# A transformer block's tail: transposes of the hidden rows by DMA, rounding on ScalarE, rows quantised before their deviation is known

### What does this kernel compute?

```python
x = x + xattn(layernorm(x), ctx, ctx, mask, ...)
x = x + retention(layernorm(x), Wq, Wk, Wv, Wg, bg, Wo, bo, gamma, beta)
x = x + ffn(layernorm(x), W1, b1, W2, b2)

def bitlinear(x, W, b):     # ffn: bitlinear(gelu(bitlinear(y, W1, b1)), W2, b2)
    w_scale = clip(mean(abs(W)), 1e-5, None)
    Wq = clip(round(W / w_scale), -1, 1) * w_scale
    x_scale = clip(max(abs(x), axis=-1), 1e-5, None)
    xq = clip(round(x * (127 / x_scale)), -128, 127) * (x_scale / 127)
    return einsum('bnd,hd->bnh', xq, Wq) + b
```

### Which lines change?

The kernel after differs in five ways.

1. The hidden rows of tiles 0 to 5 are turned by two transposing DMAs for each tile, issued by SP straight from `hq` into `hqT`, in place of PE's `turn_hidden` and ACT's `keep_hidden`. Only tiles 6 and 7 keep the way over PE. `feed_down(5)` is split: its first half goes into `tail(7)`. The ending is rearranged around that (other banks, other order; tile 7's first half is rounded by DVE, its second by ACT; DVE copies the second turned half).
2. The first of the two rounding steps of the hidden rows (multiply by the scale, add ROUND) goes from DVE to ACT (`round_hidden`). DVE keeps the limit step (`limit_hidden`), which stands behind `measure_tokens` now.
3. `quantise_tokens` subtracts the mean only, takes the largest magnitude of that, and multiplies by 1/deviation in the scale factors, so that the row-wide steps ahead of the factors don't need POOL's result. There is one more small operation.
4. POOL adds b2 to x (`add_second_bias`), right behind `add_bias`; `add_forward` becomes a single operation.
5. SP waits for w_xq to land before it loads the last four tiles of x.

```diff
--- before.py
+++ after.py
             load_weight(1)
             load_weight(0)
+            staged_ready(sp, 0)
             load_tokens(2)
...
+
+            def turn_hidden(t):
+
+                if later(t):
+                    sp.wait_ge(ffn_projected, t)
+                for half in range(2):
+                    sp.wait_ge(h_ready, 2 * t + 1 + half)
+                    sp.dma_start_transpose(hqT[:, half * FC // 2:(half + 1) * FC // 2, :],
+                                           hq[:, half * FF // 2:(half + 1) * FF // 2]).then_inc(hT_landed[half], 16)
+
+            def store(t):
                 sp.wait_ge(out_ready, t + 1)
                 sp.dma_start(out[bass.ds(t * P, P), :], X[:, bass.ds(t, 1), :].rearrange("p t d -> p (t d)")).then_inc(stored, 16)
+
+            for t in range(TURNED):
+                turn_hidden(t)
+                if t:
+                    store(t - 1)
+            with sp.Fori(TURNED - 1, T) as t:
+                store(t)
             sp.wait_ge(stored, 16 * T)
...
@@ -577,7 +594,13 @@
             def feed_down(t, chunks=range(FC), to=7):
                 for f in chunks:
                     if f % (FC // 2) == 0:
-                        pe.wait_ge(hT_kept, 2 * t + 1 + f // (FC // 2))
+                        if isinstance(t, int) and t >= TURNED:
+                            if t == T - 1 and f:
+                                pe.wait_ge(hT_kept_late, 1)
+                            else:
+                                pe.wait_ge(hT_kept, 2 * (t - TURNED) + 1 + f // (FC // 2))
+                        else:
+                            pe.wait_ge(hT_landed[f // (FC // 2)], 16 * t + 16)
                     last = pe.matmul(bank[to][:, :], hqT[:, f, :], w2q[:, f, :], start=(f == 0), stop=(f == FC - 1))
                 if chunks[-1] == FC - 1:
...
@@ -594,22 +617,25 @@
                 if back:
                     project_gated(t - 1, 4, down)
                 turn_queries_keys(t)
-                if down and more:
-                    turn_hidden(t - 2)
                 project_tokens(t, 3, down)
                 retention_scores(t, down, more)
-                if down and more:
-                    feed_down(t - 2)
+                if down:
+                    feed_down(t - 2, range(FC) if more else range(FC // 2))
                 if more:
                     turn_tokens(t + 1)
                 if back:
                     turn_quantised(t - 1)
                 retain(t)
-                if back:
-                    feed_up(t - 1, (0, 1))
-                turn_retained(t, 0 if not down else t - 1 if more else t - 2)
-                if back:
-                    feed_up(t - 1, (2, 3))
+                if more:
+                    if back:
+                        feed_up(t - 1, (0, 1))
+                    turn_retained(t, t - 1 if down else 0)
+                    if back:
+                        feed_up(t - 1, (2, 3))
+                else:
+                    feed_up(t - 1, (0,))
+                    turn_retained(t, 0, 1)
+                    feed_up(t - 1, (1, 2, 3))
             turn_tokens(0)
...
             tail(T - 1, more=False)
-            pe.wait_ge(h_biased, 4 * (T - 2) + 2)
-            turn_hidden(T - 3)
-            pe.wait_ge(r_scaled, T)
-            feed_down(T - 3, range(FC // 2))
             turn_gated(T - 1)
             feed_down(T - 3, range(FC // 2, FC))
-            project_gated(T - 1, 1, False)
+            project_gated(T - 1, 0, False)
             turn_hidden(T - 2)
             feed_down(T - 2, range(FC // 2), 2)
             turn_quantised(T - 1)
-            feed_down(T - 2, range(FC // 2, 3 * FC // 4), 2)
             pe.wait_ge(h_biased, 4 * (T - 1))
+            pe.wait_ge(hT_kept, 2)
             feed_up(T - 1, range(4))
-            feed_down(T - 2, range(3 * FC // 4, FC), 2)
+            feed_down(T - 2, range(FC // 2, FC), 2)
             turn_hidden(T - 1)
-            pe.wait_ge(ffn_biased, T - 2)
...
+            def round_hidden(t, half, scales=h_quant):
+                act.wait_ge(h_step, 4 * t + 4)
+                part = h_sb[:, half * FF // 2:(half + 1) * FF // 2]
+                act.activation(part, part, ACT.Identity, bias=rounding[:, :], scale=scales[:, 2:3]).then_inc(h_rounded, 1)
...
                     gated_high(t - 1)
+                if down:
+                    round_hidden(t - 2, 0)
+                    round_hidden(t - 2, 1)
                 keep_projected(t, 2)
                 keep_queries_keys(t)
-                if down and more:
-                    keep_hidden(t - 2, 0)
-                    keep_hidden(t - 2, 1)
                 act.wait_ge(gates_biased, t + 1)
                 act.activation(th_sb[:, :], z_sb[:, :], ACT.Tanh, scale=0.5).then_inc(tanh_ready, 1)
...
             activate_hidden(T - 2, 0)
             activate_hidden(T - 2, 1)
-            keep_hidden(T - 3, 0)
-            keep_hidden(T - 3, 1)
             activate_hidden(T - 2, 2)
+            gated_high(T - 1)
             activate_hidden(T - 2, 3)
-            gated_high(T - 1)
+            round_hidden(T - 2, 0, last_quant)
+            round_hidden(T - 2, 1, last_quant)
             keep_hidden(T - 2, 0)
             keep_hidden(T - 2, 1)
             keep_quantised(T - 1)
             for n in range(4):
                 activate_hidden(T - 1, n)
+            round_hidden(T - 1, 1, h_quant)
             keep_hidden(T - 1, 0)
...
                 pool.tensor_tensor(at, at, row_bo[:, :], ALU.add).then_inc(t_rebiased, 1)
+            def add_second_bias(t):
+
+                pool.wait_ge(y_scaled, t + 1)
+                at = X[:, bass.ds(t, 1), :].rearrange("p t d -> p (t d)")
+                pool.tensor_tensor(at, at, row_b2[:, :], ALU.add).then_inc(b2_added, 1)
                 invert_deviation(t_norm, eps_ln, 1, t + 2, t_moments, t_veps, t_rstd, t + 1)
                 invert_deviation(y_norm, eps_ln, 1, t, y_moments, y_veps, y_rstd, t - 1)
                 add_bias(t + 1)
+                add_second_bias(t - 1)
                 invert_deviation(r_norm, eps_retention, 1, t + 1, r_moments, r_veps, r_rstd, t)
...
             def quantise_tokens(t):
-                dve.wait_ge(y_rstd, t + 1)
-                dve.tensor_scalar(y_sb[:, :], tile(t), y_norm[1][:, 0, 0:1], y_norm[3][:, 0:1],
-                                  ALU.subtract, ALU.mult).then_inc(y_scaled, 1)
+                dve.wait_ge(y_moments, t + 1)
+                dve.tensor_scalar(y_sb[:, :], tile(t), y_norm[1][:, 0, 0:1], None, ALU.subtract).then_inc(y_scaled, 1)
                 dve.wait_ge(y_scaled, t + 1)
                 dve.tensor_reduce(y_quant[:, 0:1], y_sb[:, :], AX_X, ALU.max, apply_absolute_value=True).then_inc(y_step, 1)
-                quantiser(y_quant, y_step, t, 0)
+                dve.wait_ge(y_rstd, t + 1)
+                dve.wait_ge(y_step, 5 * t + 1)
+                dve.tensor_scalar(y_quant[:, 1:2], y_quant[:, 0:1], y_norm[3][:, 0:1], QUANT_EPS, ALU.mult, ALU.max).then_inc(y_step, 1)
+                dve.wait_ge(y_step, 5 * t + 2)
+                dve.reciprocal(y_quant[:, 0:1], y_quant[:, 1:2]).then_inc(y_step, 1)
+                dve.tensor_scalar(y_quant[:, 3:4], y_quant[:, 1:2], w_scale[:, 0:1], 1.0 / QB, ALU.mult, ALU.mult).then_inc(y_step, 1)
+                dve.wait_ge(y_step, 5 * t + 4)
+                dve.tensor_scalar(y_quant[:, 2:3], y_quant[:, 0:1], y_norm[3][:, 0:1], QB, ALU.mult, ALU.mult).then_inc(y_step, 1)
+                dve.wait_ge(y_step, 5 * t + 5)
                 dve.tensor_scalar(y_sb[:, :], y_sb[:, :], y_quant[:, 2:3], ROUND, ALU.mult, ALU.add).then_inc(y_rounded, 1)
                 dve.wait_ge(y_rounded, t + 1)
...
-            def quantise_hidden(t, half, scales=h_quant):
+            def limit_hidden(t, half, rounded=None):
                 part = slice(half * FF // 2, (half + 1) * FF // 2)
-                dve.tensor_scalar(h_sb[:, part], h_sb[:, part], scales[:, 2:3], ROUND, ALU.mult, ALU.add).then_inc(h_rounded, 1)
-                dve.wait_ge(h_rounded, 2 * t + half + 1)
+                dve.wait_ge(*(rounded or (h_rounded, 2 * t + half + 1)))
+                if half == 0 and isinstance(t, int) and t == T - 1:
+                    dve.wait_ge(h_turned, 2)
+                elif half == 0 and later(t):
+                    dve.wait_ge(hT_landed[0], 16 * t)
...
-            def add_forward(t, part=h_sb[:, 0:D], scales=h_quant, place=7):
+            def add_forward(t, scales=h_quant, place=7):
                 dve.wait_ge(ffn_projected, t + 1)
-                dve.scalar_tensor_tensor(out=part, in0=bank[place][:, :], scalar=scales[:, 3:4],
-                                         in1=row_b2[:, :], op0=ALU.mult, op1=ALU.add).then_inc(ffn_biased, 1)
-                dve.wait_ge(ffn_biased, t + 1)
-                dve.tensor_tensor(tile(t), tile(t), part, ALU.add).then_inc(out_ready, 1)
+                dve.wait_ge(b2_added, t + 1)
```

(37 more changed lines are left out.)

### Where does the old version spend its time?

How to read it: one execution, slowest core, us unless ns; L and a number is a source line. 1 busy time by engine, 2 the same in 40 slices (tenths; PEclk the granted TensorE clock), 3 DMA queues, 4 the chain that set the end, 5 groups by cost and what they waited for, 6 DMA issues and landing times.

```text
span 757.9 us, 18684 instructions
## 1 busy us (share of the span) xinstructions
PE 718.3 (95%) x7449; PEld 585.3 (77%) x7464; DVE 419.6 (55%) x1100; ACT 325.7 (43%) x699; POOL 187.4 (25%) x151
## 2 busy tenths in 40 slices
PE   4999999999999999999999999998979999999875
PEld 1789888888888898888888888786857877776542
DVE  4832333333655435534532333376378998989785
ACT  3425555463443344443434443653134443453232
POOL 2510000002976565564610000001101101111010
PEclk9999999999999999999999999999889999999998
DMA  7242234332231232221112113541000000000000
GB/s 249 91 171 85 95 114 142 106 106 79 92 112 47 79 109 73 75 87 49 45 31 62 31 31 106 206 169 68 1 1 15 0 14 14 0 14 15 1 14 28
DMA packets 33956, 53.63 MB, mean 71 GB/s; under 512 B 2416, under 2 KB 23152, under 8 KB 32656
## 3 DMA queue, kind: packets, MB, share of 16 engines
q1 hardware_dynamic: 29168, 36.05, 14.7%
q0 software_dynamic: 3328, 16.78, 6.4%
q10 hardware_dynamic: 1440, 0.53, 0.3%
HBM read 51.19 MB, written 2.16 MB: 70 GB/s over the span
## 4 chain that ended last, share of the span: by engine, by line
PE 89%; DVE 5%; DMA 2%; issue 2%; ACT 1%; POOL 0%; SPq 0%; POOLq 0%; DVEq 0%; ACTq 0%
PE bank L228 67%; PE bank L565 4%; PE bank L406 4%; PE bank L581 3%; PE bank L420 3%; PE bank L397 3%; DMA stage<-in_w_xq 2%; PE bank L528 1%; DVE s_sb L1240 1%; PE bank L515 1%; PE bank L574 1%; DMA stage<-in_w_xo 1%; PE bank L502 1%; PE bank L537 1%; DVE h_max L1247 0%
## 5 line engine op out<-in xcount | busy, mean ns | idle before, releaser
L228 PE MATMUL bank<-ctx_high,wk_high 128*128 128x258 f32 x512 | 147.5, 288 | 0.3 <-ACT kT L696 0.2
L228 PE MATMUL bank<-ctx_low,wk_high 128*128 128x258 f32 x512 | 144.6, 282 | 0.0
L228 PE MATMUL bank<-ctx_high,wk_low 128*128 128x258 f32 x512 | 144.1, 281 | 0.0
L228 PEld LDWEIGHTS bank<-ctx_high,wk_high 128*128 128x128 f32 x512 | 96.8, 189 | 13.8 <-issue 13.4
L228 PE MATMUL bank<-wv_high,ctx_high 128*128 128x512 f32 x256 | 105.9, 414 | 0.0
L228 PE MATMUL bank<-wv_low,ctx_high 128*128 128x512 f32 x256 | 101.2, 395 | 0.0
L228 PE MATMUL bank<-wv_high,ctx_low 128*128 128x512 f32 x256 | 100.8, 394 | 0.0
L706 ACT ACTIVATE vals<-bank 128x512 f32<-128x512 f32 x64 | 38.2, 598 | 144.2 <-PE bank L228 144.2
L228 PEld LDWEIGHTS bank<-ctx_low,wk_high 128*128 128x128 f32 x512 | 96.7, 189 | 0.0
L228 PEld LDWEIGHTS bank<-ctx_high,wk_low 128*128 128x128 f32 x512 | 96.4, 188 | 0.0
L696 ACT ACTIVATE kT<-bank,bxk 128x257 f32<-128x257 f32 x128 | 60.2, 472 | 57.0 <-PE bank L228 56.7
(11 more groups left out here) (202 smaller groups left out, 1377.7 us busy)
## 6 DMA issues: line engine op xcount, KB each, us to landing
raw<-in_ctx_t SPq DMA_DIRECT2D x32, 514.0 KB, 4.0
stage<-in_w POOLq DMA_DIRECT2D x16, 1024.0 KB, 5.9
X<-in_x SPq DMA_DIRECT2D x4, 512.0 KB, 9.1
v_last<-last_values SPq DMA_DIRECT2D x32, 64.0 KB
out<-X SPq DMA_DIRECT2D x8, 256.0 KB, 2.0
stage<-in_w_xv SPq DMA_DIRECT2D x1, 1024.0 KB, 8.3
stage<-in_w_xq SPq DMA_DIRECT2D x1, 1024.0 KB, 12.0
stage<-in_w_xk SPq DMA_DIRECT2D x1, 1024.0 KB, 5.6
```

Source lines behind the costliest of these rows:

```text
L228: last = pe.matmul(to, left(i, c), right(j, c), start=(c == 0 and i + j == 0), stop=(c == C - 1 and i == 1))
```

### How fast was the old version?

| | |
|---|---|
| median of 3 runs | 759.66 us (759.60 to 760.78) |
| the profiled execution | 759.65 us |
| its span in the trace | 757.9 us |
| busy in the span | PE 95%, PE's weight loads 77%, DVE 55%, ACT 43%, POOL 25% |
| one iteration of the tail's loop | 26.29 us |

### What did the forecast say?

PE was taken to bound the loop, with DVE close behind. Start 0.9, t = 1 0.3, loop 2.2, t = 7 0.3, ending 0.75 and 0.7 sum to 5.15 us: 759.65 - 5.15 = 754.5 us, range 750.5 to 758.8.

### Did it help?

The edit saved 0.97% of the run time.

The changed kernel took 752.38 us (median of 4 runs, 752.05 to 753.57); the kernel before took 759.63 us beside it. The ratio is 0.9903, interval 0.9875 to 0.993: 7.2 us faster, inside the range and 2.1 us under the forecast of 754.5.

The account below looks back on a forecast made before the run.

Parts of the forecast that it names:

- The loop: Iterations t = 2 to 6: 0.45 us gained in each, 2.2 us in all (ends 1.5 and 4.4).
- PE's 0.88 us: Loop: turn_hidden's 16 matmuls leave PE, 0.88 us per iteration, gained only if DVE comes earlier by as much.
- The rival with POOL quiet: Loop keeps all 0.88 us, t = 1 and 7 some 0.7 us each; 751.5 us in all; chance 0.16.
- The transposes: Hidden rows turned by DMA in the loop: 3 to 4 us to landing, hidden under 7 and 7.8 us of cover.
- The late rival: Transposing DMAs land late and PE stalls at feed_down: 769 us at 6.0 us per half, slower; chance 0.18.
- Rounding on ACT: Loop: ACT rounds hidden halves at 1.25 us each; 1.3 us of slack hides DVE's wait; nothing on the path.
- The start: SP's wait for w_xq brings PE's first projection from 19.69 to about 18.8: 0.9 us gained (0 to 1.4).
- the 1.4 us: Start: 0.5 MB of later loads moved before w_xq landed, 1.4 us at that stretch's rate; w_xq lands that much earlier.
- My lower end of 0: Start: lower bound of the 0.9 us gain forecast from SP's wait for w_xq (0 to 1.4).
- The ending: From retain(7): 0.75 us from earlier quantised rows and feed_up(7), 0.7 from one addition fewer; bounds 0.7 to 2.2.
- The terms without the start: Forecast gains of 0.3 us in t = 1, 2.2 loop, 0.3 in t = 7, 0.75 and 0.7 at the end.
- my 0.3: t = 1, where DVE's chain sets retain directly: 0.3 us gained (to 1.0 with POOL quiet).

Follow-up runs that it names:

- the four combinations: Iteration times: kernel before 26.29 us; changed kernel with deviation first 26.18; changed kernel with transposes back on PE 26.33; changed kernel itself 25.78.

### Why was the prediction right, and where it wasn't?

**The loop: right, in mechanism and size.** I took 0.45 us per iteration and 0.50 was measured. That PE's 0.88 us could only be kept as far as DVE followed is what the four combinations show: 26.29, 26.18, 26.33, 25.78. I had the rounding end 0.3 us after POOL's new addition. It ends at 630.55, the addition at 630.26. The rival with POOL quiet said that the loop would keep all 0.88 us; moving the addition made it so (26.29 to 25.41), by a change of order that the changed kernel doesn't have.

The Trainium skill's "SBUF — State Buffer", section Who interferes with whom, has a rule for this row: DVE in its two-port modes and POOL exclude each other for a whole instruction, whichever issues first going ahead, and a DVE instruction with two inputs from SBUF contends with POOL's reads too. The trace agrees that DVE is held up, 0.49 us alone and 1.60 beside POOL, and 0.74 against 1.32 for the shift with two inputs from SBUF. Which one issued first it doesn't show: DVE's record starts 0.05 us ahead of POOL's, and POOL's spans are rough. It agrees also that a reduction is spared: the maximum (L1251) took 0.69 us beside POOL's first addition.

**The transposes: right.** 3.2 us to landing, where I took 3 to 4 by the stores' 2.0. The late rival fell, but its price was too low: with 5 us of wait each its formula gives 777 us (759.65 + 5 x (5.0 - 0.88) - 2.95), and the kernel took 786, because the formula left out the slow matmuls after a wait. Of the two pages of the Trainium skill that I weighed, the trace sides with "Advanced Engine Details and Errata", X-Bar Transpose (TRN2), though a transpose is a third slower: 3.2 us for a half of eight blocks beside 2.4 us for a store of the same bytes. It speaks against the 10.5 us, an estimate, that eight times the figure of the Trainium skill's "VectorE: DVE Perf Modes", The three transpose paths, would make.

**Rounding on ACT: the size right, the worth rightly nil.** 1.24 us each in the loop where I took 1.25, and no difference to the loop when undone. The reason is the one that I gave: DVE waits for PE before the residual addition, 1.43 us where I had 1.3 of slack.

**The start: wrong.** I took 0.9 us and the runs show 0 (751.1 without against 751.0 with, at 0.989). The failed step is the 1.4 us: I divided the 0.5 MB of later loads by a rate (0.36 MB/us; at the 295 GB/s of the earlier trace rows it would be 1.7 us), as if w_xq landed as soon as all the bytes up to it could have gone through at that rate. Two things were put at nothing. The last bytes do not come at that rate: 3.6 MB are through by 13.0 us, the last 0.1 MB only between 13.4 and 14.7, with few DMA engines busy. And ACT starts 0.4 to 0.5 us after the last byte. So with the wait ACT starts at 13.87 to 15.10 us, and not at 13.0. That the later loads, in the kernel before, only filled engines that were done with w_xq, and so delayed nothing, fits this but is not shown: its trace doesn't tell whose bytes moved when. My lower end of 0 held the term.

**The ending: right in its last addition; the rest near in size, by another way.** One 0.75 us operation stands after the last matmul, where two stand with the merge undone. For the rest I had DVE's scale for tile 6 as late as before relative to `retain`(7), at +14.1 us. That step failed: it is ready at +12.2, where it was at +13.9 (its last operation, before and after):

```profile
727.97 0.19 DVE L1203 TENSOR_SCALAR last_quant<-last_quant,w_scale 128x1 f32<-128x1 f32 x1
```

```profile
722.05 0.19 DVE L1240 TENSOR_SCALAR last_quant<-last_quant,w_scale 128x1 f32<-128x1 f32 x1
```

That is 1.7 of the 2.5 us by which the quantised rows come earlier, 19.0 us behind `retain`(7) instead of 21.5; I had said 0.6. Up to 0.86 us of it is `retain`(7) itself, at the lower clock before, 1.94 us against 1.08; the rest goes with the new order of the ending, and no run separates the two. ACT's rounding, which I had taken for the cause, takes 1.4 us off DVE's chain; how much of that reaches the end no run shows. PE takes the rows up only at 730.13, 1.1 us after they are ready, behind tile 6's down projection, and the down projection of the last tile starts 32.9 us after `retain`(7), not 34.0. Together with the addition that makes the 1.87 us, where I had 1.45.

**What the sum had no term for: the clock.** The terms without the start make 4.25 us; with the sizes that the marks show (0.25 more in the loop, 0.25 in t = 7, 0.4 in the ending) they make 5.15, and 5.1 to 5.4 was measured at equal clock. That this is also the sum I forecast is luck: 0.9 us of the start were not there, and as much came in elsewhere, some of it from the clock at `retain`(7). The medians differ by 6.3 to 7.2. I put the remaining 1 to 2 us down to stretches in which PE ran at 1.2 GHz after standing still, t = 1 above all, without an experiment that shows it. From 530 to 555 us the granted clock was 0.84 before and 0.88 after, and in five more profiles whose code is the same there `retain`(0) to `retain`(1) took 23.1 to 25.9 us, so the 1.58 us can't be told from my 0.3. I had worked out each wait and left out what follows on it. Which execution loses how much differs from run to run; what decides that I can't show.

### What carries over to other kernels?

When two engines are level, list what each would need alone, and expect of any one relief only the gap to the next limit: here four combinations gave 26.29, 26.18, 26.33 and 25.78 us, and the last wait ahead of the common point told which engine to relieve next. Before you give an operation to a second engine, look at what the first one does at the moment at which it will run; a 1.27 us addition on POOL stretched a DVE pass on the critical chain by 1.1 us, to save DVE 0.7 us that nobody waited for, until it was put elsewhere. And price a wait of the matmul engine with the slow matmuls behind it.

### What did the hardware show that I had not expected?

A transposing DMA of 256 KB within SBUF took 3.2 us to landing and 1.3 us of SP's queue to issue; the store of as many bytes took 2.4.

A DVE pass of 0.49 us took 1.60 us beside a POOL addition of 1.26 us, although DVE's record starts first (628.95 against 629.00, and POOL's spans are rough): it ended 0.3 us after POOL's, while POOL's took no longer than alone (1.27 to 1.29).

The last tenth of a megabyte of the loads came slowly: the DMA engines' share fell to 0.28 from 13.0 to 13.8 us and 0.04 from 13.8 to 15.0, with nothing moving after 14.5, and ACT, which waited for it, started at 14.93.

The matmul engine, when it had stood still for 2.16 us and soon after stood again, was granted 1.2 GHz in t = 1 (0.50 from 554 us); with a first standstill of 1.09 us it kept 2.4 GHz. Nine profiles with the longer standstill and four with the shorter agree.
